# Gaps of 32 to 256 bytes between the SBUF tiles that TensorE reads, in a gated cross-attention kernel

## Chip, cores and metric

One core of one Trainium2 chip. The metric is the device time of one execution in microseconds; three runs of the kernel before gave 272.75 to 274.81 us, median 274.63 us.

## What is computed

Thirty-two independent batches, each with 128 rows of x (512 wide) and 128 rows of memory (256 wide), all in float32. Cut to what matters:

```python
memory_proj = einsum('bme,de->bmd', memory, W_mem)
scores = einsum('bnd,bmd->bnm', hidden_states, memory_proj) / sqrt(D)
attn = softmax(scores)
memory_context = einsum('bnm,bmd->bnd', attn, memory_proj)
gate = sigmoid(einsum('bnf,df->bnd', concat([hidden_states, memory_context]), W_gate) + b_gate)
fused = hidden_states + gate * memory_context
out = fused * rsqrt(mean(fused**2) + 1e-6) * norm_w
```

## The kernel before

The batches go in 8 groups (NG) of 4 (GB). memory_proj is never formed: x is multiplied with W_mem first (stage_q), the result with the memory (stage_scores), the attention weights with the memory (stage_a), and that result with W_mem (context) and with wa, the product of W_mem and the memory half of the gate weights, which is made once at the start (gate_a). gate_x is the x half of the gate.

Every operand of TensorE is kept as two float32r tiles, a rounded part and what is left (names on _hi and _lo; mt and at hold both parts side by side). `product` (L606) makes one product of three matmuls, hi by hi (L608), hi by lo (L609), lo by hi (L610); its second argument holds the weights, that is the stationary operand, its third the moving operand of 512 columns. `side_by_side` (L612) needs two matmuls (L614, L615) with a moving operand of 256 columns, both parts of which lie behind one another. Each matmul has weights of its own, so there is one weight load (128 columns) to each matmul. In the rows an operation is named out<-moving,weights.

Which tiles meet in which stage, with the matmuls of one group:

| stage | weights | moving operand | matmuls of a group |
|---|---|---|---|
| stage_q L620 | w | xt | 24 of 512 columns |
| stage_scores L633 | q | mt | 16 of 256 |
| stage_a L654 | m | at | 16 of 256 |
| gate_x L663 | xt | wx | 48 of 512 |
| gate_a L673 | a | wa | 24 of 512 |
| context L681 | a | wt | 24 of 512 |

In the start there are besides: 24 matmuls of 512 columns for wa (weights w, moving wc, L727) and four transposes of 128 columns (L651, weights attn, moving ident). Twelve matmuls in bfloat16 (L713) come first of all.

The order is written out by hand for each engine. PE's `slots` (L689) runs, for the batches b of group g, gate_x, then (b = 0) stage_q or (b = 1) stage_scores of group g+1, gate_a and context, and at the end stage_a of g+1. VectorE makes the _lo parts (L410), the sums of halves (L432), the softmax's small steps and three passes over each result (L479, L486, L493, L501); ScalarE makes the _hi parts (L272), exp, tanh and squares; GpSimd the inverse root. The attention weights are transposed by VectorE in blocks of 32 (L455) and by DMAs through DRAM (L172, L175), and come back as at.

The tiles are laid in SBUF one behind another in the order in which `sb` (L47) is called, each start on a multiple of 32 bytes. The tiles that TensorE reads in the loop, L57 to L66, are 4,096, 8,192 or 16,384 bytes in each partition. The steps inside them from one 128-column piece to the next are 512 bytes or multiples of it. So all of them, and each 128-column piece of them, start at the same residue modulo 512 bytes; the same holds for wc (L68) and ident (L72). attn (L84) stands behind four tiles of 16 bytes (L79, L80, L82, L83), each of which takes 32, and so starts 128 bytes further modulo 512 than ident.

Of the kernel before, what the change touches and what calls it, by code (L numbers as in the profile page):

```python
# [3 lines left out]

F32 = mybir.dt.float32
F32R = mybir.dt.float32r
# [5 lines left out]
P = 128  # L12
B, S, D = 32, 128, 512
M, E = 128, 256
GB = 4
NG = B // GB
DC, EC = D // P, E // P
# [8 lines left out]
def gated_cross_attention(nc, x, x_t, mem, mem_t, w_mem, w_mem_t, w_gate_t, b_gate, norm_w, out):  # L26
# [19 lines left out]
    with ctx:  # L46
        def sb(name, shape, dt=F32):  # L47
            return ctx.enter_context(nc.sbuf_tensor(name, shape, dt))

        def bank(name):  # L50
            return ctx.enter_context(nc.psum_tensor(name, [P, 512], F32))

# [1 line left out]
            return ctx.enter_context(nc.semaphore(name))  # L54


        w_hi, w_lo = sb("w_hi", [P, DC, E], F32R), sb("w_lo", [P, DC, E], F32R)  # L57
        wt_hi, wt_lo = sb("wt_hi", [P, EC, D], F32R), sb("wt_lo", [P, EC, D], F32R)
        wx_hi, wx_lo = sb("wx_hi", [P, DC, D], F32R), sb("wx_lo", [P, DC, D], F32R)
        wa_hi, wa_lo = sb("wa_hi", [P, EC, D], F32R), sb("wa_lo", [P, EC, D], F32R)  # L60
        xt_hi, xt_lo = sb("xt_hi", [P, 2, GB, DC, S], F32R), sb("xt_lo", [P, 2, GB, DC, S], F32R)
        mt = sb("mt", [P, GB, EC, 2, M], F32R)
        m_hi, m_lo = sb("m_hi", [P, GB, E], F32R), sb("m_lo", [P, GB, E], F32R)
        q_hi, q_lo = sb("q_hi", [P, EC, GB, S], F32R), sb("q_lo", [P, EC, GB, S], F32R)
        at = sb("at", [P, GB, 2, S], F32R)
        a_hi, a_lo = sb("a_hi", [P, GB, EC, S], F32R), sb("a_lo", [P, GB, EC, S], F32R)  # L66

        wc_hi, wc_lo = sb("wc_hi", [P, DC, D], F32R), sb("wc_lo", [P, DC, D], F32R)  # L68
        wx_raw = sb("wx_raw", [P, DC, D])
# [32 lines left out]
        blocks_dram = nc.dram_tensor("blocks_dram", (QB, Q, QB, GB, Q), F32, kind="Internal").ap()  # L102

        ps = [bank(f"ps{i}") for i in range(4)]
        ps_q, ps_s, ps_t, ps_a = ps[0:2], ps[2:4], ps[0], ps
        ps_gate = [bank("ps_gate0"), bank("ps_gate1")]
        ps_ctx = [bank("ps_ctx0"), bank("ps_ctx1")]


# [668 lines left out]
```

## Time and profile before

| | |
|---|---|
| device time, median of 3 runs | 274.63 us (272.75 to 274.81) |
| the profiled execution's own time | 273.32 us |
| its span in the profile | 271.5 us |
| TensorE's mean granted clock | 0.997 of 2.4 GHz |
| PE busy | 261.5 us, 96% of the span, 1256 matmuls |
| weight loads (PEld) | 217.3 us, 80% |
| VectorE | 208.5 us, 77% |
| ScalarE | 122.9 us, 45% |
| GpSimd | 40.8 us, 15% |

The span runs from the first to the last instruction; 1.8 us of the execution's own time lie around it. Matmuls are pipelined: a matmul of 512 columns is shown 0.39 us long while the next one starts 0.23 us behind it, so PE's speed is read from the distance between starts ("pitch" below), not from busy time or from the duration of one.

### The profile page before, as it was taken

How to read it: one execution, taken by the hardware profiler on the slowest of the kernel's cores; microseconds unless marked ns; L12 is line 12 of the kernel's file. 1: busy time of each engine (PE TensorE's matmuls, PEld its weight loads, DVE VectorE, ACT ScalarE, POOL GpSimd, SP SyncE). 2: the span in 40 equal slices, each digit the busy share in tenths (PEclk: the TensorE clock that was granted, in tenths of full speed). 3: DMA queues.
4: the chain of work that ended last, by engine and by line, in shares of the span. 5: the costliest groups of instructions: out<-in, count | busy, mean ns of one | idle time of the engine just before them, and what ended most of it. 6: DMA issues, size and time to landing. Idle time of an engine off the chain costs nothing.

```text
span 271.5 us, 3781 instructions
## 1 busy us (share of the span) xinstructions
PE 261.5 (96%) x1256; PEld 217.3 (80%) x1256; DVE 208.5 (77%) x346; ACT 122.9 (45%) x280; POOL 40.8 (15%) x78
## 2 busy tenths in 40 slices
PE   8889999999999999999999999999999999999990
PEld 3578888788888888888888888888888888888880
DVE  2699868887798959987698968987688966877454
ACT  4579345435364434534354525535255524333321
POOL 1034610201112100201112101121102001111211
PEclk9999999999999999999999999999999999999998
DMA  5999951424733183503824074412524060312112
GB/s 163 311 419 411 348 204 41 117 78 145 321 107 125 39 317 150 163 31 124 343 88 144 26 272 182 145 71 91 218 77 155 2 221 11 114 44 77 39 39 77
DMA packets 18541, 41.07 MB, mean 151 GB/s; under 512 B 1888, under 2 KB 8288, under 8 KB 16608
## 3 DMA queue, kind: packets, MB, share of 16 engines
q1 hardware_dynamic: 18528, 40.90, 41.9%
q8 instruction: 7, 0.11, 0.2%
q14 instruction: 6, 0.05, 0.1%
HBM read 30.67 MB, written 10.22 MB: 151 GB/s over the span
## 4 chain that ended last, share of the span: by engine, by line
PE 87%; DVE 4%; DMA 4%; SPq 2%; ACT 1%; issue 1%; DVEq 0%; POOL 0%; ACTq 0%; POOLq 0%
PE ps_gate L609 15%; PE ps_gate L608 15%; PE ps_gate L610 15%; PE ps_ctx L608 6%; PE ps_ctx L610 6%; PE ps_ctx L609 6%; PE ps L614 5%; PE ps L615 5%; PE ps L610 5%; PE ps L609 5%; PE ps L608 5%; DMA mt_raw<-mem_t_dram 2%; SPq L205 1%; SPq L204 1%; DMA spare<-blocks_dram 1%
## 5 line engine op out<-in xcount | busy, mean ns | idle before, releaser
L608 PE MATMUL ps_gate<-wx_hi,xt_hi 128*128 128x512 f32 x128 | 50.0, 391 | 0.0
L609 PE MATMUL ps_gate<-wx_lo,xt_hi 128*128 128x512 f32 x128 | 49.9, 390 | 0.0
L610 PE MATMUL ps_gate<-wx_hi,xt_lo 128*128 128x512 f32 x128 | 49.8, 389 | 0.0
L262 POOL TENSOR_TENSOR safe_sq<-mean_sq,eps 128x1 f32<-128x1 f32 x32 | 9.8, 306 | 204.3 <-ACT squares L323 204.3
L323 ACT ACTIVATE squares<-row 128x512 bf16<-128x512 f32 x32 | 20.2, 630 | 38.5 <-DVE row L493 38.5
L329 ACT ACTIVATE row<-row 128x512 f32<-128x512 f32 x32 | 20.1, 629 | 33.9 <-DVE row L479 33.9
L479 DVE TENSOR_TENSOR row<-ps_gate,bias 128x512 f32<-128x512 f32 x32 | 22.1, 690 | 12.3 <-PE ps_gate L610 11.5
L486 DVE SCALAR_TENSOR_TENSOR row<-row,ps_ctx 128x512 f32<-128x512 f32 x32 | 21.7, 679 | 12.0 <-ACT row L329 11.9
L610 PEld LDWEIGHTS ps_gate<-wx_hi,xt_lo 128*128 128x128 f32 x128 | 24.0, 188 | 5.0
L608 PEld LDWEIGHTS ps_gate<-wx_hi,xt_hi 128*128 128x128 f32 x128 | 24.1, 188 | 4.8
L609 PEld LDWEIGHTS ps_gate<-wx_lo,xt_hi 128*128 128x128 f32 x128 | 24.1, 188 | 4.6
L608 PE MATMUL ps<-xt_hi,w_hi 128*128 128x512 f32 x64 | 25.5, 399 | 0.2
L501 DVE SCALAR_TENSOR_TENSOR result<-row,inv_rms,gain 128x512 f32<-128x512 f32 (+1 forms) x33 | 24.0, 729 | 1.7 <-POOL inv_rms L265 1.7
L609 PE MATMUL ps<-xt_lo,w_hi 128*128 128x512 f32 x64 | 25.0, 391 | 0.0
L608 PE MATMUL ps_gate<-wa_hi,a_hi 128*128 128x512 f32 x64 | 25.0, 390 | 0.0
L609 PE MATMUL ps_gate<-wa_lo,a_hi 128*128 128x512 f32 x64 | 25.0, 390 | 0.0
L610 PE MATMUL ps<-xt_hi,w_lo 128*128 128x512 f32 x64 | 24.9, 389 | 0.0
L610 PE MATMUL ps_gate<-wa_hi,a_lo 128*128 128x512 f32 x64 | 24.9, 389 | 0.0
L608 PE MATMUL ps_ctx<-wt_hi,a_hi 128*128 128x512 f32 x64 | 24.9, 389 | 0.0
L609 PE MATMUL ps_ctx<-wt_lo,a_hi 128*128 128x512 f32 x64 | 24.9, 389 | 0.0
L610 PE MATMUL ps_ctx<-wt_hi,a_lo 128*128 128x512 f32 x64 | 24.9, 389 | 0.0
L272 ACT CAST a_hi<-a_sum 128x256 fp32r<-128x256 f32 x32 | 12.9, 408 | 25.7 <-DVE a_sum L432 25.7
(74 smaller groups left out, 512.5 us busy)
## 6 DMA issues: line engine op xcount, KB each, us to landing
x_rows<-x_dram SPq DMA_DIRECT2D x8, 1024.0 KB, 5.3
out_dram<-result SPq DMA_DIRECT2D x31, 256.0 KB, 2.1
xt_raw<-x_t_dram SPq DMA_DIRECT2D x7, 1024.0 KB, 7.5
mt_raw<-mem_t_dram SPq DMA_DIRECT2D x8, 512.0 KB, 7.9
m_raw<-mem_dram SPq DMA_DIRECT2D x8, 512.0 KB, 3.5
blocks_dram<-spare SPq DMA_DIRECT2D x7, 256.0 KB, 2.0
spare<-blocks_dram SPq DMA_DIRECT2D x28, 64.0 KB, 2.0
xt_raw<-x_t_dram SPq DMA_DIRECT2D x4, 256.0 KB, 3.8
```

The costliest lines, as they stand in the source:

```text
L262: pool.tensor_tensor(safe_sq[:, b:b + 1], mean_sq[:, b:b + 1], eps[:, :], ALU.add).then_inc(safe_done, 1)
L272: return act.copy(dst, src)
L323: act.activation(squares[:, b % 2], row[:, b % 2], ACT.Square, scale=SCALE, accum_out=mean_sq[:, b:b + 1]).then_inc(sq_done, 1)
L329: act.activation(row[:, b % 2], row[:, b % 2], ACT.Tanh, scale=0.5).then_inc(tanh_done, 1)
L479: dve.tensor_tensor(row[:, b % 2], ps_gate[b % 2][:, :], bias[:, :], ALU.add).then_inc(z_done, 1)
L486: dve.scalar_tensor_tensor(out=row[:, b % 2], in0=row[:, b % 2], scalar=1.0, in1=ps_ctx[b % 2][:, :], op0=ALU.add, op1=ALU.mult).then_inc( ...
L501: dve.scalar_tensor_tensor(out=result[:, b, cols], in0=row[:, b % 2, cols], scalar=inv_rms[:, b:b + 1], in1=gain[:, cols], op0=ALU.mult, o ...
L608: pe.matmul(dst, left[0], right[0], start=first, stop=False)
L609: pe.matmul(dst, left[0], right[1], start=False, stop=False)
L610: return pe.matmul(dst, left[1], right[0], start=False, stop=end)
L614: pe.matmul(dst, left[0], right, start=first, stop=False)
L615: return pe.matmul(dst, left[1], right, start=False, stop=end)
```

## The change

It moves no instruction and alters none but in its addresses. The float32r tiles that TensorE reads are allocated in another order, with five unused tiles (`gap`) between them, of 32, 32, 32, 160 and 256 bytes in each partition, 512 bytes in all. So everything from wc_hi on lies 512 bytes further than before, at its old residue.

```diff
+        gaps = itertools.count()
...
+        def gap(n):
+            sb(f"gap{n}_{next(gaps)}", [P, n // 4])
+
+        xt_hi, xt_lo = sb("xt_hi", [P, 2, GB, DC, S], F32R), sb("xt_lo", [P, 2, GB, DC, S], F32R)
+        mt = sb("mt", [P, GB, EC, 2, M], F32R)
+        at = sb("at", [P, GB, 2, S], F32R)
+        a_hi, a_lo = sb("a_hi", [P, GB, EC, S], F32R), sb("a_lo", [P, GB, EC, S], F32R)
+        gap(32)
+        q_hi, q_lo = sb("q_hi", [P, EC, GB, S], F32R), sb("q_lo", [P, EC, GB, S], F32R)
+        wa_hi, wa_lo = sb("wa_hi", [P, EC, D], F32R), sb("wa_lo", [P, EC, D], F32R)
+        gap(32)
         w_hi, w_lo = sb("w_hi", [P, DC, E], F32R), sb("w_lo", [P, DC, E], F32R)
         wt_hi, wt_lo = sb("wt_hi", [P, EC, D], F32R), sb("wt_lo", [P, EC, D], F32R)
+        gap(32)
+        m_hi, m_lo = sb("m_hi", [P, GB, E], F32R), sb("m_lo", [P, GB, E], F32R)
+        gap(160)
         wx_hi, wx_lo = sb("wx_hi", [P, DC, D], F32R), sb("wx_lo", [P, DC, D], F32R)
-        wa_hi, wa_lo = sb("wa_hi", [P, EC, D], F32R), sb("wa_lo", [P, EC, D], F32R)
-        xt_hi, xt_lo = sb("xt_hi", [P, 2, GB, DC, S], F32R), sb("xt_lo", [P, 2, GB, DC, S], F32R)
-        mt = sb("mt", [P, GB, EC, 2, M], F32R)
-        m_hi, m_lo = sb("m_hi", [P, GB, E], F32R), sb("m_lo", [P, GB, E], F32R)
-        q_hi, q_lo = sb("q_hi", [P, EC, GB, S], F32R), sb("q_lo", [P, EC, GB, S], F32R)
-        at = sb("at", [P, GB, 2, S], F32R)
-        a_hi, a_lo = sb("a_hi", [P, GB, EC, S], F32R), sb("a_lo", [P, GB, EC, S], F32R)
+        gap(256)
```

Residues modulo 512 bytes, counted from that of xt, and weights less moving operand:

| stage | weights | moving | difference before | difference after |
|---|---|---|---|---|
| stage_q | w 64 | xt 0 | 0 | 64 |
| stage_scores | q 32 | mt 0 | 0 | 32 |
| stage_a | m 96 | at 0 | 0 | 96 |
| gate_x | xt 0 | wx 256 | 0 | -256 |
| gate_a | a 0 | wa 32 | 0 | -32 |
| context | a 0 | wt 64 | 0 | -64 |
| wa, in the start | w 64 | wc 0 | 0 | 64 |
| transposes, in the start | attn 128 | ident 0 | 128 | 128 |

## Rows read from the trace of the kernel before

**Rows 1.** The page, part 1: busy us, share of the span, instructions.

```profile
PE 261.5 (96%) x1256; PEld 217.3 (80%) x1256; DVE 208.5 (77%) x346; ACT 122.9 (45%) x280; POOL 40.8 (15%) x78
```

**Rows 2.** The windows: each engine's busy us (instructions), clock, DMA share, GB/s.

```profile
54.60:264.70 210.10, 210.03 (x1024) 178.01 (x1024) 164.32 (x274) 90.77 (x212) 26.44 (x56) 1.00 0.35 127
...
116.90:147.98 31.08, 31.08 (x153) 26.36 (x152) 25.17 (x42) 14.21 (x34) 3.99 (x8) 1.00 0.42 153
```

**Rows 3.** Timeline of PE (start us, duration us): first matmuls of gate_x and stage_a.

```profile
106.02 0.39 PE L608 MATMUL ps_gate<-wx_hi,xt_hi 128*128 128x512 f32 x1
...
116.90 0.28 PE L614 MATMUL ps<-at,m_hi 128*128 128x256 f32 x1
...
117.13 0.28 PE L614 MATMUL ps<-at,m_hi 128*128 128x256 f32 x1
...
118.81 0.40 PE L608 MATMUL ps_gate<-wx_hi,xt_hi 128*128 128x512 f32 x1
...
119.97 0.39 PE L610 MATMUL ps_gate<-wx_hi,xt_lo 128*128 128x512 f32 x1
```

**Rows 4.** Timeline, all engines, where 256-column matmuls begin; PEld is the weight load.

```profile
101.36 0.28 PE L614 MATMUL ps<-mt,q_hi 128*128 128x256 f32 x1
101.36 0.19 PEld L615 LDWEIGHTS ps<-mt,q_lo 128*128 128x128 f32 x1
101.47 0.28 PE L615 MATMUL ps<-mt,q_lo 128*128 128x256 f32 x1
...
101.59 0.28 PE L614 MATMUL ps<-mt,q_hi 128*128 128x256 f32 x1
...
101.83 0.28 PE L614 MATMUL ps<-mt,q_hi 128*128 128x256 f32 x1
```

**Rows 5.** Timeline, the transposes in the start, merged four to a row.

```profile
23.02 0.59 PEld L651 LDWEIGHTS ps<-ident,attn 128*128 128x128 f32 x4
23.25 0.60 PE L651 MATMUL ps<-ident,attn 128*128 128x128 f32 x4
```

**Rows 6.** Groups of PE by line: busy us, mean ns of one, idle before.

```profile
L651 PE MATMUL ps<-ident,attn 128*128 128x128 f32 x4 | 0.6, 272 | 0.0
```

**Rows 7.** Chain of waits in order of time: start us, us, what.

```profile
13.71 0.61 DVE wc_lo L410
14.37 0.50 PE ps_ctx L608
...
23.41 0.44 PE ps L651 x4
...
40.89 0.24 PE ps_ctx L610
41.23 0.70 DVE row L486
...
51.15 2.00 DMA spare<-blocks_dram
53.18 0.63 ACT at L272
53.84 0.70 DVE at L410
54.67 0.36 PE ps L614
...
263.50 0.24 PE ps_gate L610
```

**Rows 8.** Timeline of VectorE before stage_a: start us, us, and idle before.

```profile
102.51 0.69 DVE L432 TENSOR_REDUCE scores<-ps 128x256 f32<-128x512 f32 x1
...
110.37 0.69 DVE L479 TENSOR_TENSOR row<-ps_gate,bias 128x512 f32<-128x512 f32 x1 [0.53 <-PE ps_gate L610]
...
114.82 0.69 DVE L410 TENSOR_TENSOR at<-spare,at 128x512 fp32r<-128x512 f32 x1
```

More of the change, by code:

```diff
@@ L2 @@
 from concourse import mybir
+import itertools
 from contextlib import ExitStack
```

## The prediction

> **What bounds the kernel now.** The page's busy shares come first: PE 96%, no other engine over 77% [rows 1]. Then the chain of waits: from 54.67 us to the last context it holds nothing but PE [rows 7], and in that stretch PE is busy for 210.03 of 210.10 us at a granted clock of 1.00, which is 2.4 GHz [rows 2]. So the time is the number of matmuls by the distance between their starts, and the timeline gives that distance.
>
> Where 512 columns stream, 48 matmuls lie between 106.02 and 116.90 us [rows 3]: 10.88 us / 48 = 226.7 ns each. 512 columns at 2.4 GHz are 213.3 ns, so 13.3 ns are lost at each, 32 cycles. Where 256 columns stream, 14 lie between 117.13 and 118.81 us: 120 ns each, against 106.7 ns for the columns: again 13.3 ns. A group of 120 wide and 32 narrow matmuls takes 120 x 0.2267 + 32 x 0.120 = 31.04 us; the window shows 31.08 [rows 2]. The excess is the object of this change. It is 13.3 ns x 1024 = 13.6 us in the 210 us where PE alone decides.
>
> Is it a fixed price of a matmul, or do weight load and moving stream disturb one another? Three rows speak for the second. After a narrow stage the first five wide matmuls take 1.16 us, 232 ns each [rows 3], and only then 226.7. The first two narrow ones after a wide stage take 0.23 us together and the next two 0.24 [rows 4], that is about 115 ns, an excess of 8. So the excess moves with how the two streams stand to each other, and then settles at a value that is the same for wide and narrow. And the one place where the two operands start at different residues before the change, the transposes (128 bytes apart), shows (600 - 272) / 3 = 109 ns from matmul to matmul [rows 5, 6], 2.6 ns over the 106.7 ns that 128 columns of weights take at half of 2.4 GHz; there the weight load sets the pace, and no disturbance is visible. Against it: that moving operand is short and of another kind, so its silence proves little; and in every other row the difference of residues is zero, so the dependence that the change needs is not in this trace at all.
>
> **The change, part by part.** It adds no instruction, wait or DMA and moves none. What can change is the pitch of the matmuls, and what VectorE and ScalarE need to write the moved tiles.
>
> How many matmuls count? After 54.67 us all: 7 groups x 96 wide (gate_x, gate_a, context) and 6 x 24 (stage_q) are 816 wide; 7 x 16 (stage_a) and 6 x 16 (stage_scores) are 208 narrow; together the 1024 of the window [rows 2]. Before that the chain of waits is on PE from 14.37 to 23.4 us and from about 25.3 to 40.9 us [rows 7]: some 30 wide and 16 narrow in the first, some 60 wide and 16 narrow in the second, by the order in the code and the pitch. Between 41.2 and 54.7 us the chain runs through VectorE, DMAs and ScalarE, so what PE saves there is given back as a longer wait for at, which is 0.15 us late already (53.84 + 0.69, against 54.67 us). Sum: 906 wide and 240 narrow.
>
> What is an excess worth? Lower end: 2.1 ns (about the transposes' rest) instead of 13.3, a saving of 11.2: 906 x 11.2 = 10.1 us and 240 x 11.2 = 2.7 us, and 0.4 us for the slow five after narrow stages (14 times 5 x 5.3 ns): 13.2 us. Middle: the 115 ns of the first narrow ones, 5.3 ns less each: 4.8 + 1.3 + 0.2 = 6.3 us. Upper end: the 232 ns of the first five wide ones made permanent, 5.3 ns more each: 4.8 + 1.3 = 6.1 us lost. I take 5 ns of excess left, between the transposes' 2 and the narrow ones' 8, because six stages get five different distances and it would be a surprise if each of them hit the best: 8.3 ns saved x 906 = 7.5 us, x 240 = 2.0 us, and 0.4 us: 9.9 us.
>
> The Trainium skill bears on the lower end. "TensorE: Matmul & The Clock Gate" (Wait — 56ns, not 53.3ns?) gives back-to-back matmuls of 512 columns at 2.4 GHz as 215.7 ns, measured in bfloat16. By that figure the saving on the wide ones would be 11.0 ns x 906 = 10.0 us, an estimate that differs from the lower end by nothing that counts. This trace shows 226.7 ns for float32r and has no bfloat16 at that clock.
>
> VectorE and ScalarE: the tiles stay on multiples of 32 bytes, so I price their passes at nothing, from below and above 0 to 0.02 us a pass (the last digit of the rows). The cover is PE's own work: at_lo is ready at 115.51 us and stage_a starts at 116.90 us, 1.39 us of slack [rows 8, 3]. What is late next if PE gets faster? A group shrinks to 120 x 0.2183 + 32 x 0.1117 = 29.8 us. VectorE works 25.2 us of it, 85%. From the first scores (102.51 us) to at_lo it needs 13.0 us, 0.53 of them idle, while PE goes from there to stage_a in 14.4 us. With some 62 matmuls 8.3 ns shorter this is 13.9 us: the slack falls to 0.9 us, at the lower end (11.2 ns) to 0.7 us. It stays positive. The tail after the last context (264.9 to 271.5 us) is VectorE, ScalarE, GpSimd and the store, and stays.
>
> Against the profiled execution's own 273.32 us: 273.3 - 9.9 = 263.4 us. The median of the runs, 274.63 us, is 0.5% above that execution; I leave the forecast at 263.4.
>
> **The rivals.**
>
> First: nothing happens, because the excess is a price that a float32r matmul pays at each change of weights, whatever the addresses. For it: 13.3 ns for 256 and 512 columns alike, for _hi and _lo, and for all of the stages, whose tiles lie at quite different addresses. Against it: 232 and 115 ns above; but a transient at a stage's edge could come from the width alone, and with all residues equal the evenness proves only that multiples of 512 bytes don't matter. Time: 273.3 us by the profile, up to 274.6 by the median. A sentence of the skill stands behind this rival: the same page (Step-by-step: what each phase is for) states that PE has two independent read ports and that loading the next weights takes no read bandwidth from the running matmul. By that rule the sum is zero, 273.3 us. The 232 and 115 ns [rows 3, 4] fit it badly, but no row excludes it.
>
> Second: the full gain. All distances are good ones and each matmul falls to the lower end: 273.3 - 13.2 = 260.1 us. For it: the transposes at a distance of 128 bytes. Against it: a load of 128 columns reads 512 bytes, while the moving operand reads twice that in the same time, so a head start of 32 or 64 bytes is soon used up, and only gate_x (256 bytes, 48 of the 120 wide) has a large one.
>
> Third, on the other side: it gets slower. The 226.7 ns could be the best rhythm into which two streams with equal residues fall, and the 232 ns before it what they cost while out of step. Shifted streams would then stay out of step: gate_x is the place that decides, with 384 of the 984 wide matmuls. With every stage at the transient's price: 273.3 + 6.1 = 279.4 us; with gate_x alone (336 of its matmuls after 54.67 us and some 20 before) + 1.9 us, 275.2 us, which is the point from which it shows at all. For it: the fall from 232 to 226.7 always goes one way. Against it: the narrow ones begin at 115 and rise to 120, so the settled rhythm is not the best one.
>
> **How the numbers follow.** Part of the excess goes, 263.4 us, between 260.5 and 270: 0.38. The full gain, 260.1: 0.15. Nothing, 272.7 to 275: 0.30. Slower: 0.14. The rest, 0.03, is a gain or loss under 1%. Three runs of the kernel before lie within 0.8%, so about 1% is what can be told from no change. Faster by over 1%: 0.53; within 1%: 0.33; slower: 0.14. The range goes from 259.0 us (the full gain and 1 us of scatter; about 0.05 lies below) to 276.0 us (no change at the high end of the runs, and gate_x alone slower; about 0.1 lies above). The likeliest case's own range is 260.5 to 270 us.
>
> **What the profile after would show.** PE still near 96% busy at a clock of 1.00, 1256 matmuls, VectorE's 208.5 us unchanged. The pitch, read as above from the first and last start of a stage, must fall below 226.7 and 120 ns; my value is 218 and 112. It can differ by stage, and that is the best test: the six differences of residue then have six pitches. A group of 29.8 us instead of 31.08. First rival: 226.7 and 120 everywhere. Third: over 230 in gate_x. If the pitch falls but the time does not, the step on slack was wrong, and a wait of PE for at (L410) would stand before stage_a in the groups after 54.67 us, where there is none now. If VectorE's passes got longer, pricing them at nothing was wrong.

## The result, and the profile after

The changed kernel is slower: median 276.48 us (275.77 to 277.50, 4 runs) against 274.00 us for the kernel before (272.75 to 274.81, 4 runs, one more than were known ahead of the prediction); ratio 1.0106, 95% interval 1.0072 to 1.0140. The forecast was 263.4 us, with a range from 259.0 to 276.0 us. The profiled execution took 275.77 us, 2.45 us more than the one before.

The page, part 1, of the changed kernel:

```profile
PE 264.4 (97%) x1256; PEld 216.7 (79%) x1256; DVE 208.5 (76%) x346; ACT 122.9 (45%) x280; POOL 40.7 (15%) x78
```

PE has 2.9 us more of work in as many instructions, VectorE and ScalarE have not a tenth of a us more [rows 1]. The chain of waits (start us, us, what), its places that answer to [rows 7]:

```profile
54.38 0.36 PE ps L627
...
265.95 0.25 PE ps_gate L623
266.30 0.70 DVE row L492
```

From stage_a of group 1 to the last matmuls all is PE as before. Taken from the nanosecond starts in the traces, this stretch was 210.02 us long and is now 212.79: 2.76 us more. Stage_a begins 0.29 us earlier, from the start, and the tail is the same; that leaves the 2.45 us. The windows (columns as in [rows 2]) show one group from its stage_a to the next, at full clock, PE never idle:

```profile
148.92:180.41 31.49, 31.49 (x153) 26.33 (x152) 25.15 (x42) 14.23 (x34) 3.99 (x8) 1.00 0.41 150
```

31.49 us against 31.08: 0.41 us a group. Where in the group, the timeline of PE tells; here the starts of some of its stages and, in gate_x behind context, each matmul until the rhythm is even:

```profile
90.60 0.40 PE L621 MATMUL ps<-xt_hi,w_hi 128*128 128x512 f32 x1
...
96.20 0.39 PE L621 MATMUL ps_gate<-wa_hi,a_hi 128*128 128x512 f32 x1
...
97.59 0.39 PE L621 MATMUL ps_ctx<-wt_hi,a_hi 128*128 128x512 f32 x1
...
98.97 0.39 PE L621 MATMUL ps_gate<-wx_hi,xt_hi 128*128 128x512 f32 x1
99.20 0.40 PE L622 MATMUL ps_gate<-wx_lo,xt_hi 128*128 128x512 f32 x1
99.43 0.39 PE L623 MATMUL ps_gate<-wx_hi,xt_lo 128*128 128x512 f32 x1
99.66 0.40 PE L621 MATMUL ps_gate<-wx_hi,xt_hi 128*128 128x512 f32 x1
99.89 0.39 PE L622 MATMUL ps_gate<-wx_lo,xt_hi 128*128 128x512 f32 x1
100.13 0.39 PE L623 MATMUL ps_gate<-wx_hi,xt_lo 128*128 128x512 f32 x1
...
101.72 0.28 PE L627 MATMUL ps<-mt,q_hi 128*128 128x256 f32 x1
```

The pitch of stage_q is (96.20 - 90.60) / 24 = 233.3 ns, of gate_a (97.59 - 96.20) / 6 = 232 ns. In gate_x the first five take 1.16 us, 232 ns each, and the seven left (101.72 - 100.13) / 7 = 227 ns: its 256 bytes cost nothing, the stage ahead of it does. Summed over a group, each stage from its first start to that of the next:

| stage | before, us | after, us | difference |
|---|---|---|---|
| stage_q, 24 matmuls | 5.44 | 5.60 | +0.16 |
| gate_a, 24 | 5.47 | 5.60 | +0.13 |
| gate_x, 48 | 10.91 | 11.01 | +0.10 |
| context, 24 | 5.44 | 5.49 | +0.05 |
| stage_scores and stage_a, 32 narrow | 3.83 | 3.79 | -0.03 |

The sum is +0.41 us, the whole of it. So the pitch does depend on the residues, and mostly the wrong way. The experiments ask which distance does what. "Distance" is from here on the start of the moving operand less that of the weights, modulo 512 bytes or less.

### The profile page after: what moved, and what is told of

Read it like the earlier page. It is cut to its first block, busy times and chain, and to the rows that moved or that the text cites. A ratio compares the mean times of both kernels' runs of the same rounds, so it can differ in the third digit from the quotient of the medians.

```text
span 274.0 us, 3781 instructions
## 1 busy us (share of the span) xinstructions
PE 264.4 (97%) x1256; PEld 216.7 (79%) x1256; DVE 208.5 (76%) x346; ACT 122.9 (45%) x280; POOL 40.7 (15%) x78
## 4 chain that ended last, share of the span: by engine, by line
PE 87%; DVE 4%; DMA 3%; SPq 2%; ACT 1%; issue 1%; DVEq 0%; POOL 0%; ACTq 0%; POOLq 0%
PE ps_gate L621 15%; PE ps_gate L623 15%; PE ps_gate L622 15%; PE ps_ctx L623 6%; PE ps_ctx L621 6%; PE ps_ctx L622 6%; PE ps L627 5%; PE ps L628 5%; PE ps L621 5%; PE ps L622 5%; PE ps L623 5%; DMA mt_raw<-mem_t_dram 2%; SPq L218 1%; SPq L217 1%; DMA blocks_dram<-spare 1%
```

## The experiments

**Matmuls by themselves, 16 distances.** Nothing of the reference is computed in the four maps; zeros are stored. Cut to the lines that make a float32r matmul, the body is:

```python
for n, (w, m, cols, count, kind) in enumerate(TESTS):
    b = banks[n % 2]
    for i in range(count):
        ...
            left = weights[:, w // 4 + 128 * (i % 4):][:, 0:P]
            right = moving[:, m // 4 + 512 * (i % 2):][:, 0:cols]
        last = pe.matmul(b[:, 0:cols], left, right, start=True, stop=True)
```

> Matmuls alone, nothing of the reference is computed (the output is zeros). 28 matmuls each at 16 distances of the moving operand from the weights (0 to 480 bytes modulo 512, steps of 32), first with 512 columns and then with 256. Theory A (the distance of the two residues sets the pitch): distance 0 shows 226.7 and 120 ns as in the kernel before; 32 bytes (as gate_a) about 233 ns and 64 bytes (as context) about 228 ns, 448 bytes (as stage_q) about 233 ns and 256 bytes (as gate_x) about 229 ns; some distance may be under 226 ns. Theory B (not the distance, but that the residues are unequal, or the program around them, breaks a steady rhythm): all distances but 0 show one and the same pitch, or all 16 show 226.7 ns.

Windows of it, each from the first matmul of one distance to the first of the next, 28 matmuls; distances 64, 224, 256, 288 and 320, with 512 columns:

```profile
43.08:49.50 6.42, 6.42 (x29) 5.26 (x28) 0.00 (x0) 0.00 (x0) 0.00 (x0) 1.00 0.00 0
...
75.66:82.19 6.53, 6.53 (x30) 5.26 (x28) 0.00 (x0) 0.00 (x0) 0.00 (x0) 1.00 0.00 0
82.19:88.56 6.37, 6.37 (x30) 5.25 (x28) 0.00 (x0) 0.00 (x0) 0.00 (x0) 1.00 0.00 0
88.56:95.10 6.54, 6.54 (x30) 5.25 (x29) 0.00 (x0) 0.00 (x0) 0.00 (x0) 1.00 0.00 0
95.10:101.51 6.41, 6.41 (x29) 5.26 (x28) 0.00 (x0) 0.00 (x0) 0.00 (x0) 1.00 0.01 3
```

6.37 us / 28 is 227.5 ns at 256 bytes, its slow beginning included; its neighbours show 233. And 320 repeats 64. The mean of the last 16 pitches at each distance, in ns:

| distance, bytes | 0 | 32 | 64 | 96 | 128 | 160 | 192 | 224 |
|---|---|---|---|---|---|---|---|---|
| 512 columns | 226.7 | 233.4 | 229.1 | 233.2 | 233.3 | 234.1 | 233.3 | 233.4 |
| 256 columns | 120.0 | 117.8 | 117.8 | 119.9 | 118.8 | 117.3 | 117.8 | 118.4 |

The 512-column value at 0 is from the second and the fourth map, because the first test here began at the low clock (427 ns a matmul); the test at 256 bytes here shows the same 226.7. From 256 to 480 bytes each value comes back within 0.1 ns, and 0 is not 128: the period is 256 bytes. Theory A holds, B falls: the distances differ. The row foretells the stages of the changed kernel: gate_a (32) 233.4 against 233.3 on average there, context (64) 229.1 against 228.9, stage_q (192) 233.3 against 233.3, stage_scores (224) 118.4 against 118.2. Only stage_a (160) is off, 117.3 against 118.9; it runs at 117.3 in a kernel further down in which the wide stages stand at 0, so what runs around it matters too. Of my expectation one part missed: gate_x (256) is 226.7, not 229.

**The same with other shapes.** The same body with operands shifted together, finer steps, other widths and types.

> Matmuls alone again, output zeros: both operands shifted together, steps of 4, 8 and 16 bytes, 512 and 576 bytes, weights shifted instead of the moving operand, 384 and 128 columns, a moving operand in four blocks, one pair of addresses throughout, and bfloat16. Theory A: both shifted together gives 226.7 ns as at 0; 512 bytes as 0, 576 as 64; weights 64 bytes ahead about 233 ns as in stage_q; bfloat16, which reads half the bytes a column, shows a smaller excess than 13 ns or none. Theory B (a fixed price at each change of weights plus an effect of the absolute address): shifted together differs from 0, and bfloat16 pays the same 13 ns.

Windows of bfloat16 at distances 0 and 64, 512 columns:

```profile
152.38:158.44 6.06, 6.06 (x30) 2.76 (x30) 0.00 (x0) 0.00 (x0) 0.00 (x0) 1.00 0.00 0
158.44:164.48 6.04, 6.04 (x30) 2.74 (x28) 0.00 (x0) 0.00 (x0) 0.00 (x0) 1.00 0.00 0
```

6.04 / 28 = 215.7 ns, and the last 16 are 215.8 ns at distances 0 and 64 and 215.9 at 32; 256 columns take 109.2 ns at 0 and at 64. So bfloat16 pays 2.5 ns and does not feel the distance. This agrees with what the Trainium skill says ("TensorE: Matmul & The Clock Gate", Wait — 56ns, not 53.3ns?) of back-to-back matmuls: 215.7 ns. In float32r: both operands shifted by 32 or 64 bytes 226.6 and 226.7; distance 512 as 0 (226.6) and 576 as 64 (228.9); weights 64 ahead 233.3; steps of 4, 8 and 16 bytes 236.6, 233.4 and 231.6; 384 columns 173.3 at 0 and at 64, which is 13.3 ns over the columns; the same two addresses throughout, or four blocks as in xt, as otherwise (229.1 at 64, 226.7 at 0). 128 columns at distance 0 take 111.6 ns. Theory A holds. One row I could not place then: 256 columns with the weights 64 ahead took 113.3 ns here, and 117.8 in the first map.

**Order without gaps, and one gap alone.** The changed kernel's order of allocation is kept and all gaps go; or, in the second diff, which is against that kernel without gaps, only wx stands off.

```diff
-        gap(32)
...
-        gap(160)
...
-        gap(256)
```

> The changed kernel with all gaps taken out: its new order of the tiles alone. Theory A: 226.7 and 120 ns in all stages, a group of 31.08 us, as before the change. Theory B' (the new order, not the gaps, costs): a group of 31.49 us and 233 ns in stage_q and gate_a, as after the change.

```profile
147.98:179.06 31.08, 31.08 (x154) 26.36 (x152) 25.17 (x42) 14.24 (x34) 3.99 (x8) 1.00 0.42 152
```

A group took 31.08 us, wide stages 226.7 ns once even: the order of the tiles costs nothing, the gaps cost it all.

```diff
         m_hi, m_lo = sb("m_hi", [P, GB, E], F32R), sb("m_lo", [P, GB, E], F32R)
+        gap(256)
         wx_hi, wx_lo = sb("wx_hi", [P, DC, D], F32R), sb("wx_lo", [P, DC, D], F32R)
+        gap(256)
```

> Only wx stands 256 bytes off, all other differences are 0. Theory A: gate_x 229.4 ns on average as after the change, the other stages 226.7 and 120 ns, a group of 31.2 us. Theory B: a group as long as with all gaps, 31.49 us, since what decides is that the rhythm is broken somewhere.

A group of 31.08 us and gate_x at the same pitches as before the change, 226.7 ns once even. Both expectations missed: mine had taken gate_x's 229.4 ns in the changed kernel for its own. The single execution was nevertheless 2.2 us longer in the span. The chain of waits says where; first the kernel before, then this one:

```profile
5.66 5.72 DMA mt_raw<-mem_t_dram
```

```profile
5.65 6.98 DMA mt_raw<-mem_t_dram
...
23.29 0.60 DVE wx_lo L420
24.03 0.47 PE ps_gate L618
```

The first load of mt was complete at 12.63 us instead of 11.38, and the matmuls for wa behind it were as much later (1.26 us). The first gate_x, which came straight behind them at 21.88 us before, now waited for wx_lo and began 2.15 us later. So the load accounts for 1.3 of the 2.2 us and the wait for VectorE for the rest; that this wait follows from the late load is likely and not shown. stage_a of group 1 began at 56.87 us against 54.67 [rows 7], and from there to the last matmul it was 210.03 us as before. Timed, it is the same:

> wx alone at 256 bytes, timed. Theory A with a period of 256 bytes: no difference from the kernel before, ratio 0.997 to 1.003; the single look at it was 2.2 us longer in the span, all of it ahead of the first stage_a, and that is scatter of the loads in the start. Rival: the gap costs something in the start each time, ratio 1.007.

Ratio 1.0026, interval 0.9995 to 1.0058: the rival's 1.007 falls, and no difference is seen. The kernel before, timed beside it, ranged from 272.35 to 276.28 us. So from here on the length of a group decides and not a single execution's time.

**One part of the change at a time.** Each of the next kernels has one gap ahead of its tile and a second behind it that fills up to 512 bytes (for wa: 32 and 480), so that nothing else moves modulo 512; the kernel for the narrow stages has two such pairs, before q and before m.

> Of the change only the gap before wa is made, so gate_a alone has a difference, 32 bytes. Theory A: gate_a at 233 ns, and the five matmuls of context behind it slow by 26 ns together though its own difference is 0: a group of 31.08 + 24 x 0.0065 + 4 x 0.026 = 31.34 us. Rival (each stage pays for its own difference alone): context stays at 226.7 ns, a group of 31.24 us.

> Of the change only the gap before w: stage_q at 64 bytes, and the product for wa in the start. Theory A: 24 matmuls of stage_q at 233.3 ns, and the first five of gate_a behind it slow by 26 ns together: a group of 31.08 + 24 x 0.0066 + 0.026 = 31.26 us. Rival (a stage pays only for its own difference): 31.24 us and gate_a at 226.7 ns from its first matmul on.

> Of the change only the gap before wt: context at 64 bytes. Theory A: context near 229 ns, a slow beginning of gate_x behind it (about 26 ns, three times a group): a group of 31.08 + 24 x 0.0024 + 3 x 0.026 = 31.22 us. The parts (wa 0.25, w 0.18, wt 0.14, the narrow ones -0.03) then sum to about 0.54 us, more than the 0.41 us of the whole change, because two neighbouring stages that are both off share one switch. Rival (no carrying over): context alone, 31.14 us.

> Of the change only the differences of the two narrow stages, 32 bytes in stage_scores and 96 in stage_a. Theory A: 118.3 and 118.5 ns instead of 119.6, the wide stages as before, a group of 31.08 - 32 x 0.0013 = 31.04 us. Rival (the gaps do nothing good anywhere): a group of 31.08 us or more, because the wide stages behind the narrow ones start worse.

> wx at 128 instead of 256 bytes, all other differences 0. Theory A with a period of 256 bytes: gate_x at 233.3 ns, a slow start in the stage behind it, a group of about 31.08 + 48 x 0.0066 + 4 x 0.026 = 31.50 us. Rival (only the period of 512 bytes, and 256 was good by being far away): 128 bytes is halfway good, gate_x under 230 ns.

Groups, from one start of stage_a to the next:

| kernel | distances that are not 0 | a group, us | against 31.08 | expected |
|---|---|---|---|---|
| gate_a alone | 32 | 31.33 | +0.25 | 31.34 |
| stage_q alone | 192 | 31.27 | +0.19 | 31.26 |
| context alone | 64 | 31.35 | +0.27 | 31.22 |
| the narrow stages alone | 224 and 160 | 31.05 | -0.03 | 31.04 |
| gate_x at 128 | 128 | 31.38 | +0.30 | 31.50 |
| the whole change | all | 31.49 | +0.41 | |

One of these groups as the windows show it, that of gate_a alone:

```profile
150.65:181.98 31.33, 31.33 (x153) 26.36 (x152) 25.16 (x42) 14.22 (x34) 3.98 (x8) 1.00 0.41 151
```

With gate_a alone, the context stages behind it, at distance 0, run at 231, 234, 229, 232, 232 and 227 ns, on average 230.9 instead of 226.7: the slow matmuls after a switch of distance are real, and the rival without them falls. It falls for stage_q alone as well: gate_a behind it begins with 231, 231, 236, 228 and 232 ns. For context alone I had expected half of what came, in context (+0.12 us, expected 0.06) and in gate_x behind it (+0.14, expected 0.08): entered from a stage at distance 0, its six matmuls take 236, 235, 232, 232, 225 and 230 ns, while in the changed kernel, entered from gate_a, they take 225, 229, 232, 226, 229 and 233. So a stage of six matmuls is nearly all entry, and the parts (0.25 + 0.19 + 0.27 - 0.03 = 0.68 us) sum to more than the whole. In the narrow stages alone, 0.06 us are won in them and 0.03 lost in the wide ones behind, so that rival falls too. gate_x at 128 runs at 232.7 ns on average: being half of 256 away is no help, and 256 was good only because it counts as 0. Of the 0.12 us less than expected, half is in gate_x itself (+0.26, expected 0.32) and half in its neighbours (+0.05, expected 0.10), which show three to five slow matmuls.

**Narrow stages between wide ones.** 16 matmuls of 256 columns at each of 17 placements, then 12 wide ones at distance 0.

> Matmuls alone, output zeros. 16 matmuls of 256 columns at various distances, each between 12 of 512 columns at distance 0, as a narrow stage stands in the kernel. Theory A (pitch set by the moving operand's start less the weights' start, modulo 256 bytes; a switch costs some slow matmuls before the new rhythm is reached): weights 64 bytes ahead 113 to 118 ns, other distances 117 to 120 ns, and the 12 wide ones behind each begin with about five at 228 to 236 ns and end at 226.7. Rival C (absolute addresses matter besides the distance): weights at 64 with the moving operand at 0 differs from weights at 0 with the moving operand at 192, in 48 matmuls too; and both at 64 differs from 120 ns.

Weights 224 ahead were best, 116.8 ns; behind them the wide ones began with 233, 235, 229, 232 and 231 ns, as behind distance 0. Both at 64: 120 ns as at 0. 48 matmuls with the weights 64 ahead and 48 with the moving operand 192 ahead both took 117.8 ns, so rival C falls for these pairs too, and the 113.3 ns of the second map stayed unexplained. Nor is it the only value that differs between maps: with a distance of 32, stretches of 16 matmuls took 116.8 and 116.9 ns here, and 28 took 117.8 in the first map.

**The gaps in 16-byte steps, and two rhythms.**

> Matmuls alone, output zeros: 512 columns at the odd multiples of 16 bytes, and 256 columns with the weights 64 bytes ahead behind different predecessors, where two maps differed (113.3 against 117.8 ns). Theory A (0 is the best distance for 512 columns): all eight between 228 and 235 ns, none under 226.7. Theory A also leaves room for one distance having two steady rhythms, chosen by what ran before: 113 ns behind the 128-column matmuls or behind wide ones that are themselves 64 bytes off, 117.8 ns behind wide ones at 0. Rival: some distance between the multiples of 32 is better than 0 (under 226 ns), and then gaps could still have won; and the 113.3 ns does not come back, being an accident of that one run.

512 columns at 16, 48, 80, 112, 144, 176, 208 and 240 bytes: 231.7, 233.3, 231.4, 231.5, 233.3, 230.9, 234.7 and 233.3 ns. None is under 226.7, so no gap of a multiple of 16 bytes shortens a wide matmul. Two windows, 24 matmuls each of 256 columns with the weights 64 ahead, the first behind others at distance 0, the second behind 128-column ones:

```profile
85.88:88.71 2.83, 2.83 (x27) 2.83 (x25) 0.00 (x0) 0.00 (x0) 0.00 (x0) 1.00 0.00 0
94.53:97.32 2.79, 2.79 (x27) 2.79 (x26) 0.00 (x0) 0.00 (x0) 0.00 (x0) 1.00 0.00 0
```

The second stretch is shorter though its first matmul alone took 169 ns; its last 16 pitches are 113.3 ns, those of the first 117.8. Twelve wide matmuls with the weights 64 ahead followed that stretch, and behind them 113.3 came again. Yet further on, behind 28 matmuls of 128 columns and 28 such wide ones, it was 117.8, while in the second map the very same two stretches, with the same addresses, were followed by 113.3. One distance has two steady rhythms. The expectation that the stretch just before picks one is refuted by this pair; what picks it stays open.

**What is left of the idea.** All wide stages at 0, q and m 224 bytes ahead of mt and at; the diff is against the kernel without gaps.

```diff
         a_hi, a_lo = sb("a_hi", [P, GB, EC, S], F32R), sb("a_lo", [P, GB, EC, S], F32R)
+        gap(224)
         q_hi, q_lo = sb("q_hi", [P, EC, GB, S], F32R), sb("q_lo", [P, EC, GB, S], F32R)
+        gap(288)
...
+        gap(224)
         m_hi, m_lo = sb("m_hi", [P, GB, E], F32R), sb("m_lo", [P, GB, E], F32R)
+        gap(288)
```

> All wide stages at distance 0, both narrow stages with the weights 224 bytes ahead, the best of the distances tried for 256 columns (116.8 ns against 119.6). Theory A: a group of 31.08 - 32 x 0.0028 = 30.99 us, the time 0.6 us or 0.2% less than before, hardly to be told from it: ratio 0.996 to 1.000. Rival: the wide stages behind start worse and it is no gain, a group of 31.08 us or more.

A group took 31.00 us, the narrow stages 116.6 ns; from stage_a of group 1 to the last matmul 209.56 us instead of 210.02. Ratio 0.9979, interval 0.9942 to 1.0015: 12 runs can't tell it from no change, and it is no version to prefer on the clock alone.

## Why the prediction was wrong

- **What bounds the kernel** held: PE alone from 54.4 us on, full clock, no new wait. VectorE and ScalarE at nothing held as well (208.5 and 122.9 us).
- **That the pitch depends on the residues** held. The first rival, a fixed price, falls with the first map. The rule behind it in the Trainium skill, two independent read ports, in "TensorE: Matmul & The Clock Gate" (Step-by-step: what each phase is for), fits bfloat16 here (215.8 ns at 0 and at 64) and does not fit float32r (226.7 to 236.6 ns by distance); for float32r the measurement decides.
- **The step that failed is the price of an excess, "I take 5 ns of excess left".** It was 13.3 ns, and in the changed kernel it is 20 in stage_q and gate_a and 15.6 in context; only the narrow ones fell, to 11.5 and 12.2. Three readings led there. The transposes' 109 ns, "2.6 ns over" the load, was taken as a good distance at work; float32r matmuls of 128 columns at distance 0 show 111.6 ns, so that near-floor comes mostly from the width. The narrow ones' 115 ns at a stage's edge was taken to show that a better rhythm exists; in nanosecond starts only the first pitch is short (114 ns, then 119 and 120), so it was one matmul and not a rhythm. That a better rhythm exists was a lucky guess: for 256 columns it does (113.3 and 117.8 ns), but it was carried over to 512, where none was found. And the transient's 232 ns were read only as a disturbance that a gap might avoid, though the same row says that the wide matmuls leave it for 226.7 by themselves. A slip besides: the lower end took 2.1 ns for the transposes' rest, which its own rows give as 2.6; that makes 12.7 us and not 13.2, and changes nothing here.
- **The third rival was right in kind:** 226.7 ns is the best rhythm of the wide matmuls, and shifted streams stay above it. Its price of 5.3 ns a matmul was near for stage_q and gate_a (6.6 each) and wrong in sign for the narrow ones. Its place was wrong: gate_x does not decide, because 256 bytes count as 0; it pays only for what runs ahead of it. stage_q and gate_a carry 0.29 of the 0.41 us. "Multiples of 512 bytes don't matter" was as much as the rows before could say, and the period of 256 was not to be read from them.
- **The range** ended at 276.0 us, 0.5 below the median, because I let that rival decide at gate_x alone there.
- **The count** was not put to a test where it was uncertain: behind 54.4 us, where all matmuls count, 2.76 us were lost. Ahead of it 0.29 us were won, but the first load of mt was complete 0.60 us earlier (10.78 against 11.38 us), more than was won, so nothing speaks for the gaps there. The start scatters by more still: stage_a of group 1 began between 53.89 and 57.28 us in the kernels traced.

## What to carry to other kernels

Where float32r matmuls of 512 columns run back to back, start weights and moving operand at the same residue modulo 256 bytes: of the distances tried (every 16 bytes, and 4 and 8) none was better. Tiles whose sizes and inner steps are multiples of 256 bytes, without gaps, do that. An excess that settles at a constant value may be the best state of a mutual disturbance and not a cost waiting to be removed: measure it by itself over the range of the parameter (one kernel gave 32 values) before laying out a program by it. And judge by the length of a steady group, since the start alone made one execution 2.2 us longer, nearly as much as the 2.76 us that this change cost.

## What was unexpected of the hardware

- The disturbance belongs to float32r: 13.3 ns for 256, 384 and 512 columns at distance 0, and 23.3 ns for 512 columns at a distance of 4 bytes; bfloat16 shows 2.5 ns at the distances tried (0, 32 and 64 bytes).
- It depends on the distance modulo 256 bytes; where both operands lie made no difference to the wide matmuls (226.6 and 226.7 ns with both shifted by 32 or 64 bytes).
- After a switch of distance, or of width, about two to ten matmuls run at 224 to 241 ns until the rhythm is even, so short stages pay mostly for their entry.
- At one distance two steady rhythms exist, 113.3 and 117.8 ns for 256 columns, and the same two stretches ahead were followed once by the one and once by the other. What picks the rhythm, what inside the chip makes it and which of the two streams waits, no run here shows.
